# Routing every token through the expert slots instead of computing 128 of them densely, in an AdaLN, BitNet FFN, long convolution and top-2 MoE kernel

### What does this kernel compute?

```python
x = x + ffn(adaln(x))
z = depthwise_causal_conv(x, taps)
logits = einsum('bsd,de->bse', z, Wr)
w, sel = top_k(logits, 2); w = softmax(w)
gate = einsum('bsk,bske->bse', w, one_hot(sel, 8))
for e in range(8):
    out = out + gate[..., e:e+1] * (einsum('bsd,df->bsf', z, We[e]) + be[e])
x = x + out
```

### What does the change do?

The dense path (row ND) is removed with its matmuls, its accumulator, its load and its store. All tokens go through slots, of which there are now 71. Idle lanes get an index above the last token, and the scatter carries a bound that skips them. ZS holds the channels in the order in which the convolution leaves them; the rows of each expert are loaded in the same order, by four DMAs for each expert. The two stores of z have a semaphore each.

```diff
-    MT = NK - 2 + E - 1
+    MT = NK + E - 1
...
-    sp.dma_start(ACC[:], bass.AP(out.tensor, ND * D, [[OB * D, CB], [S * D, BH], [1, D]])).then_inc(acc_in, 16)
...
-    sp.dma_start(WRAW[e][:], We[e].rearrange("(k p) f -> p k f", p=P)).then_inc(w_in[1][e % (E // 2)], 16)
+    for k in range(KD):
+        sp.dma_start(WRAW[e][:, k, :], bass.AP(We.tensor, (e * D + P // NJ * k) * D, [[D, P // NJ], [NI * D, NJ], [1, D]])) \
+            .then_inc(w_in[1][e % (E // 2)], 16)
...
-    sp.wait_ge(acc_done, 2 * E)
-    sp.dma_start(bass.AP(out.tensor, ND * D, [[OB * D, CB], [S * D, BH], [1, D]]), ACC[:]).then_inc(out_done, 16)
-    sp.wait_ge(out_done, 16)
...
     pool.indirect_dma_start(x1_d, bass.IndirectOffsetOnAxis(IDS[:, m:m + 1].bitcast(U32), 0), YS[m % UN][:], None,
-                            compute_op=ALU.add).then_inc(y_out[m % UN], 16)
+                            bounds_check=TOK - 1, oob_is_err=False, compute_op=ALU.add).then_inc(y_out[m % UN], 16)
...
-    nc.scalar.copy(ZS[h][:, :, 0:D].rearrange("p s (j i) -> p s j i", j=NJ)[:, :, :, i:i + GI],
-                   bank[r % 4].rearrange("p (i j o) -> p o j i", i=GI, j=NJ)[:, ::-1]).then_inc(z_done, 1)
+    nc.scalar.copy(ZS[h][:, :, NJ * i:NJ * i + NJ * GI],
+                   bank[r % 4].rearrange("p (c o) -> p o c", o=OB)[:, ::-1]).then_inc(z_done, 1)
...
-    if r == 18:
-        act.wait_ge(zdt_done, 1)
-        nc.scalar.copy(ZDH[:].rearrange("p k m -> p (k m)"), bank[6]).then_inc(zdh_done, 1)
...
-    nc.vector.memset(CNT[:, :, ND], 0.0).then_inc(cnt_done, 1)
...
-    v(nc.vector.scalar_tensor_tensor(out=PADR[:], in0=NUM, scalar=0.5, in1=PADR[:], op0=ALU.is_lt, op1=ALU.mult))
+    v(nc.vector.tensor_scalar(PADR[:], NUM, 0.5, float(TOK + 1), ALU.is_lt, ALU.mult))
...
-    nc.vector.scalar_tensor_tensor(out=ACC[:], in0=bank[6 + n % 2], scalar=GD[:, e:e + 1], in1=ACC[:],
-                                   op0=ALU.mult, op1=ALU.add).then_inc(acc_done, 1)
...
-    for k in range(first, last):
-        for j, (zz, part) in enumerate(((ZDH, 0), (ZDH, 1), (ZDL, 0))):
-            x = nc.tensor.matmul(bank[6 + n % 2], zz[:, k, :], W2[:, where[e], part, k, :],
-                                 start=(k == 0 and j == 0), stop=(k == KD - 1 and j == 2))
...
-    if m < LATE:
-        dense(m + 1)
-    if m + 1 == LATE:
-        dense(E // 2 - 1)
-        turn_r(m + 1, (i + 1) % UN)
-    if 0 <= m - E < E // 2:
-        dense(m - E + E // 2)
```

More of the change, by code:

```diff
@@ L68, in adaln_ffn_moe @@
     PITCH = B * (S + OB)
-    ND = OB - 1
     CC = NK // 4
@@ L218, in adaln_ffn_moe @@
         b = a + UZ * ZP
-        RE, PADR = (place(n, b + MW * i, [P, MT]) for i, n in enumerate(("RE", "PADR")))
+        PADR = place("PADR", b, [P, MT])
         b += 2 * MW
-        PIDN, LIM, KEPT, ROUND = (place(n, b + 8 * i, [P, UN if i == 3 else 1]) for i, n in
-                                  enumerate(("PIDN", "LIM", "KEPT", "ROUND")))
+        LIM, KEPT, ROUND = (place(n, b + 8 * i, [P, UN if i == 2 else 1]) for i, n in
+                            enumerate(("LIM", "KEPT", "ROUND")))
         assert b + 32 <= a_h - 2 * P
@@ L226, in adaln_ffn_moe @@
         b2 = (E + 1) * (NT + 1) + 7
[L227 to L230, removed]
+        WAITS = place("WAITS", b, [P, E, NT], I32)
+        HITS = place("HITS", b + NR, [P, E, NT])
+        assert b % 8 == 0 and b2 % 8 == 0 and b + 2 * NR <= a_bd + 3 * GI * 2 * P
         a = a_h + OB * ZP
@@ L234, in adaln_ffn_moe @@
         MROW = place("MROW", a, [P, E, NT], BF16)
-        GD = place("GD", a + NR // 2, [P, E])
         a += NR // 2 + E
@@ L238, in adaln_ffn_moe @@
         a += CC * MT
-        ZDH, ZDL = (place(n, a + D * i, [P, KD, P], F32R) for i, n in enumerate(("ZDH", "ZDL")))
-        a += 2 * D
+        UPTO = place("UPTO", a, [P, E + 1, NT + 1])
+        a += b2
         TEXP, TPLC, IDG, IDS = (place(n, a + MW * i, [1 if i < 2 else P, MT], I32) for i, n in
@@ L279, in adaln_ffn_moe @@
         PIDX = [PIX[:, h:h + 1] for h in range(2)]
-        PADC = place("PADC", a + 7 * E, [P, 1])
         SG2 = [place(f"SG2{i}", a + 8 * E + 8 * i, [P, 1]) for i in range(UN)]
@@ L286, in adaln_ffn_moe @@
         a += 3 * NK
-        ACC = place("ACC", a, [P, D])
-        a += D
         assert a <= a_s + 8 * D + 5 * (D // 2) + 2 * D + FF // 2
@@ L308, in adaln_ffn_moe @@
         st_in, xw_copied, xw_v = [sem(f"st_in{i}") for i in range(2)], sem("xw_copied"), sem("xw_v")
-        z_out, z_free = sem("z_out"), sem("z_free")
+        z_out, z_free = [sem(f"z_out{h}") for h in range(2)], sem("z_free")
         ext_in = sem("ext_in")
@@ L349, in adaln_ffn_moe @@
         trz_done, zh_done, zl_done, exp_done, ys_done = (sem(n) for n in ("trz_done", "zh_done", "zl_done", "exp_done", "ys_done"))
[L350 to L354, removed]
+        VM2 = 25
         PIECES = [(0, 4), (4, 12), (12, IA), (IA, IB), (IB, IC), (IC, NI)]
@@ L360, in group, with store_z @@
             return r % NG
-        def z_rows(h):
-            return bass.AP(z_d.tensor, h * BH * S * ZW, [[OB * ZW, P], [ZW, OB], [1, ZW]])
+        def store_z(queue, h):
+            queue.dma_start(bass.AP(z_d.tensor, h * BH * S * ZW, [[OB * ZW, P], [ZW, OB], [1, ZW]]),
+                            ZS[h][:, :, 0:ZW].bitcast(I32)).then_inc(z_out[h], 16)
         def piece_of(g):
@@ L424, in adaln_ffn_moe @@
         NUMS = CC // 4
-        def listed(q):
-            return CC if q % 2 else ND
         @block.sync
@@ L631, in _ @@
             sp.wait_ge(gates_in, 1)
-            sp.dma_start(z_rows(0), ZS[0][:, :, 0:ZW].bitcast(I32)).then_inc(z_out, 16)
+            store_z(sp, 0)
+            sp.sem_inc(z_out[1], 1)
             sp.wait_ge(conv_done, NG + 7)
             load_expert(0)
-            sp.wait_ge(z_out, 16)
-            sp.wait_ge(zdt_done, 1)
+            sp.wait_ge(z_out[0], 16)
             load_expert(1)
@@ L641, in _ @@
             sp.wait_ge(slots_done, 1)
-            halves = [sp.value_load(FLAG[0:1, m:m + 1], min_val=16, max_val=32) for m in range(LATE)]
+            halves = [sp.value_load(FLAG[0:1, m:m + 1], min_val=1, max_val=17) for m in range(LATE)]
             for half in halves:
-                sp.wait_ge(z_out, half)
+                sp.wait_ge(z_out[1], half)
                 sp.sem_inc(z_free, 1)
@@ L650, in _ @@
             sp.wait_ge(first_done, 1)
-            sp.wait_ge(z_out, 32)
+            sp.wait_ge(z_out[1], 17)
             load_bias(LATE, E)
@@ L656, in _ @@
             load_expert(7)
-            sp.wait_ge(acc_in, 16)
             def rows_of(m, i, _):
@@ L886, in gather @@
                 if m == LATE:
-                    pool.wait_ge(z_out, 32)
+                    pool.wait_ge(z_out[1], 17)
                 pool.indirect_dma_start(ZR[m % UZ][:, 0:ZW].bitcast(I32), None, z_d, bass.IndirectOffsetOnAxis(IDG[:, m:m + 1].bitcast(U32), 0)) \
@@ L1064, in numbers @@
                     act.wait_ge(tab_done, q - 1)
-                for c in range(listed(q)):
+                for c in range(CC):
                     i = nc.scalar.activation(BOH[q % 2][:, c, 0, :], BOX[q % 2][:, c, :], ACT.Copy, scale=float(c + 1 + CC * (q // 2)))
-                    if c % 4 == 3 or c == listed(q) - 1:
+                    if c % 4 == 3:
                         i.then_inc(num_done, 1)
             def high(e):
-                act.wait_ge(w_in[1][e % (E // 2)], 16 * (2 + 2 * e // E))
+                act.wait_ge(w_in[1][e % (E // 2)], 16 + 16 * KD * (1 + 2 * e // E))
                 nc.scalar.copy(W2[:, where[e], 0], WRAW[e][:]).then_inc(wh_done, 1)
@@ L1100, in _ @@
                     high((r - 27) // 2)
-            act.wait_ge(z_out, 16)
             act.wait_ge(gates_in, 2)
             act.wait_ge(z_done, 2 * NG)
-            nc.scalar.dma_start(z_rows(1), ZS[1][:, :, 0:ZW].bitcast(I32)).then_inc(z_out, 16)
+            store_z(nc.scalar, 1)
             def z_high(m, i):
@@ L1388, in _ @@
             v(nc.vector.memset(MROW[:, :, 0:1], 0.0))
-            v(nc.vector.tensor_scalar(PADC[:], PIDX[0], float(OB), float(ND + 1), ALU.mult, ALU.add))
-            v(nc.vector.tensor_scalar(PIDN[:], PIDX[0], -float(ND), -float(ND + P * (NK - 2)), ALU.mult, ALU.add))
             v(nc.vector.tensor_scalar(LIM[:], PIDX[0], float(P), float(P), ALU.mult, ALU.add))
@@ L1393, in _ @@
             v(nc.vector.tensor_scalar(ROUND[:], IOSF[:, 0:UN], -1.0 / UN, (UN - 1) / UN - 0.5 + 0.5 / UN, ALU.mult, ALU.add))
-            v(nc.vector.tensor_scalar(RE[:], IOSF[:, 0:MT], float(P), PIDN[:], ALU.mult, ALU.add))
             def wide(m):
@@ L1415, in _ @@
             v(nc.vector.tensor_tensor(CNT[:].rearrange("p e n -> p n e"), OH1[:], OH2[:], ALU.add))
-            nc.vector.memset(CNT[:, :, ND], 0.0).then_inc(cnt_done, 1)
-            dve.wait_ge(cnt_done, 1)
             nc.vector.tensor_tensor_scan(CUM[:].rearrange("p e n -> p (e n)"), MROW[:].rearrange("p e n -> p (e n)"),
@@ L1464, in _ @@
```

(21 more changed lines are left out.)

### What does the profiler show before the change?

How to read it: one execution, slowest core, us unless ns; L and a number is a source line. 1 busy time by engine, 2 the same in 40 slices (tenths; PEclk the granted TensorE clock), 3 DMA queues, 4 the chain that set the end, 5 groups by cost and what they waited for, 6 DMA issues and landing times.

```text
span 833.9 us, 13284 instructions
## 1 busy us (share of the span) xinstructions
PE 740.0 (89%) x3835; PEld 489.1 (59%) x3874; DVE 542.5 (65%) x784; ACT 435.2 (52%) x716; POOL 490.4 (59%) x756
## 2 busy tenths in 40 slices
PE   1744689999999999999999799997879999999994
PEld 0111245555555555655555489985668888888883
DVE  2467989888888888758885335684553665444442
ACT  2055466778777787567776423571432343333331
POOL 1036888777877777747762320012553888888873
PEclk9986899999999999989999998998799999999997
DMA  9985136566677877537655466868965899999985
GB/s 359 387 308 171 32 77 111 117 145 140 146 150 148 165 138 149 127 80 165 140 105 114 86 125 46 278 243 286 293 109 95 150 163 168 165 167 165 167 151 76
DMA packets 224504, 133.55 MB, mean 160 GB/s; under 512 B 181090, under 2 KB 185186, under 8 KB 223282
## 3 DMA queue, kind: packets, MB, share of 16 engines
q1 hardware_dynamic: 206770, 92.17, 45.2%
q0 software_dynamic: 15456, 36.26, 23.8%
q10 hardware_dynamic: 2208, 4.28, 1.6%
HBM read 74.18 MB, written 37.52 MB: 134 GB/s over the span
## 4 chain that ended last, share of the span: by engine, by line
PE 73%; DMA 9%; SPq 7%; DVE 4%; issue 3%; POOL 2%; ACT 2%; POOLq 0%; DVEq 0%; ACTq 0%
PE PS L1847 20%; PE PS L1654 12%; PE PS L1666 12%; PE PS L1677 12%; PE PS L1731 6%; PE PS L1698 3%; PE PS L1828 3%; SPq L436 2%; DMA z_scratch<-ZS 2%; SPq L521 2%; DMA WRT<-in_Wr 2%; PE PS L1707 2%; PE PS L1689 1%; PE PS L1819 1%; DMA QyT<-Qy 1%
## 5 line engine op out<-in xcount | busy, mean ns | idle before, releaser
L1847 PE MATMUL PS<-W,ZH 128*128 x552 | 179.9, 407 | 8.8 <-DVE W L1377 8.8
L1654 PE MATMUL PS<-W,QyT 128*128 128x512 bf16 x499 | 124.8, 391 | 27.3 <-DMA QyT<-Qy 16.5
L897 POOL DMA_INDIRECT out_x<-YS,IDS x69 | 109.4, 1585 | 58.2 <-ACT YS L1125 32.0
L1125 ACT ACTIVATE YS<-YS,SG 128x512 f32<-128x512 f32 x69 | 50.0, 724 | 152.8 <-DVE YS L1574 120.8
L1666 PE MATMUL PS<-W,QyT 128*128 128x512 bf16 x500 | 121.5, 382 | 0.6
L1847 PEld LDWEIGHTS PS<-W,ZH 128*128 128x128 f32 x552 | 100.5, 192 | 28.0 <-issue 10.0
L1677 PE MATMUL PS<-W,QT 128*128 128x512 bf16 x498 | 114.7, 381 | 0.9 <-issue 0.2
L888 POOL DMA_INDIRECT ZR<-z_scratch,IDG x69 | 69.8, 1011 | 70.0 <-DVE IDG L1498 32.3
L1847 PE MATMUL PS<-W,ZL 128*128 x276 | 109.8, 398 | 0.0
L1549 DVE TENSOR_TENSOR ZL<-PS,ZH 128x512 fp32r<-128x512 f32 x69 | 47.7, 692 | 91.1 <-ACT ZH L1111 91.1
L958 ACT ACTIVATE SG<-PS,sm 128x1024 f32<-128x1024 f32 x64 | 71.3, 1114 | 60.0 <-PE PS L1654 60.0
(11 more groups left out here) (267 smaller groups left out, 1171.2 us busy)
## 6 DMA issues: line engine op xcount, KB each, us to landing
X<-in_x SPq DMA_DIRECT2D x32, 256.0 KB, 10.0
out_x<-X SPq DMA_DIRECT2D x32, 256.0 KB, 2.5
WRAW<-in_We SPq DMA_DIRECT2D x8, 1024.0 KB, 10.4
ST<-out_x SPq DMA_DIRECT2D x28, 256.0 KB, 3.6
XR<-in_x SPq DMA_DIRECT2D x20, 256.0 KB, 3.5
z_scratch<-ZS SPq DMA_DIRECT2D x1, 4112.0 KB, 16.0
z_scratch<-ZS ACTq DMA_DIRECT2D x1, 4112.0 KB, 17.3
stage<-in_w1T SPq DMA_DIRECT2D x4, 1024.0 KB, 7.8
```

What stands on the lines that cost most here:

```text
L897: pool.indirect_dma_start(x1_d, bass.IndirectOffsetOnAxis(IDS[:, m:m + 1].bitcast(U32), 0), YS[m % UN][:], None, compute_op=ALU.add).then_ ...
L1654: i = nc.tensor.matmul(GP[:, a, :], QyT[t][:, k, :], W12[:, k, o:o + CH], start=(k == 0), stop=(k == KD - 1))
L1847: x = nc.tensor.matmul(bank[i], zz[i % 2][:, k, :], W2[:, bass.ds(q, 1), part, k, :].rearrange("p o d -> p (o d)"), start=(k == 0 and n == ...
```

### How fast was the old version?

| what | value |
|---|---|
| median of 3 runs | 838.45 us (836.51 to 839.66) |
| profiled execution | 835.71 us, span 833.9 us, mean granted clock 0.958 |
| PE busy | 740.0 us (89%) |
| DVE / ACT / POOL busy | 542.5 / 435.2 / 490.4 us |
| chain that ended last | PE 73%, DMA 9%, SPq 7%, DVE 4% |
| slot matmuls (L1847) on that chain | 20% of the span |

### What happened to the run time?

Faster: a run takes 0.63% less time than it did.

The changed kernel took 832.25 us (median of 14 runs) against 837.65 us before (14 runs): ratio 0.9937, 95% interval 0.9923 to 0.9952. It is 5.3 us faster (0.0063 x 837.65).

The account below looks back on a forecast made before the run. TensorE's train of slots, 3.19 us each, was taken as the bound: 11.2 us less, 6.4 more, 2.3 and about 1 less, 1 to 3 less, some 9 less, near 829; set at 830 us, range 822 to 846.

Parts of the forecast that it names:

- 1 us off for the bound: Forecast time set a little above the sum, at 830 us instead of near 829, for what the scatter's bound may cost.
- Four late groups count, at 2.81 us each, four early ones don't: TensorE's train: removing four dense groups there saves 11.2 us; the four done during z's store and gather give nothing.
- Two slots cost 2 x 3.19 us: TensorE's train: two more slots at 3.19 us each add 6.4 us.
- The last store, that of the accumulator ACC, gives 2.3 us and about 1 us around it: Kernel's end: the store of ACC goes, saving 2.3 us of wait and an estimated 1 us around it.
- Skipped scatters land sooner, worth 1 to 3 us: Last slots, mostly idle lanes: a skipped scatter should land sooner than one of 128 rows, saving 1 to 3 us.
- Loads and stores lie beside the path: Channel order, four weight loads for an expert and separate semaphores lie beside the path; stores keep their size.
- The rival, GpSimd slowed by the bound: GpSimd's train, without slack at 3.19 us: 0.3 us more for a scatter adds 20 us, about 848 us; chance about a quarter.

### Why was the prediction right in direction and range, and which terms were off?

The prediction was a gain of some 8 us, to 830 us; the changed kernel took 832.25 us, 5.3 us less than the kernel before. The main cause of the gain is that four of the eight dense groups of matmuls had stood in TensorE's unbroken train of slots. Left out alone they shortened the train by 11.26 us and the kernel by 10.4 us; the two added slots gave 6.4 us of the train back, a net 4.88 us in the trace.

The terms of the prediction add up to 9.1 to 11.1 us less, of which it took the low end, and then 1 us off for the bound. The trace has 4.7 us less. The train is right to 0.1 us; the tail gave 1.5 us and not 4.3 to 6.3, and the train began 1.7 us later, a term put at nothing. That the forecast was as near as 2 us owes something to taking the low end and to the allowance for a bound that cost nothing. The gain of 0.63% lies just above the 0.5% that the prediction gave 0.62 of the chances, with an interval from 0.48 to 0.77%.

- **Four late groups count, at 2.81 us each, four early ones don't.** Right. Without the late ones alone the train was 11.26 us shorter; without the early ones alone the kernel took 0.9995 of its time (0.9978 to 1.0011). The early ones had run from 557 to 576 us, beside the store of z. Behind the gather the splitting of the weights held the slots up to 613 us, which the prediction does not name. Without the early groups TensorE stood idle longer, and its granted clock was 0.57 of full speed on average from 575 to 590 us, so mostly at 1.2 GHz and not at 2.4, but TensorE did not set the time there. The Trainium skill (TensorE: Matmul & The Clock Gate, Part 1) says that the clock is throttled by default and activity releases it; the trace agrees, with TensorE busy 5.3 of those 15 us. That fall of the clock was over when the train began. In the changed kernel with each expert in one load it was not, and there the train's first group and the transposes behind it took 1.6 us longer (one profile).
- **Two slots cost 2 x 3.19 us.** Right for the train: with 69 slots in the changed kernel, which still hold all tokens, it is 6.4 us shorter. The prediction stopped there. The two idle slots cost 1.5 us more in the tail, and the whole kernel took 8.2 us less without them.
- **The last store, that of the accumulator ACC, gives 2.3 us and about 1 us around it.** This step failed. SyncE's wait for the store was read as the end of the kernel, and nothing was asked about the engine that came next. GpSimd's closing drain, issued behind its last scatter, takes 6.3 to 6.6 us, and was done only 1.5 us before SyncE. With the store alone left out of the kernel before, the tail went from 11.46 to 10.0 us, 1.5 us and not 3.3.
- **Skipped scatters land sooner, worth 1 to 3 us.** They do land sooner, 2.7 us after their issue against 4.5, and alone that is worth what was said: with the bound alone in the kernel before the tail is 2.5 us shorter (9.0 us, ratio 0.9977). But it does not add to the term before it, since both are cut off where GpSimd's drain ends. In the changed kernel SyncE is through at 825.7 us and GpSimd's drain lasts to 829.0. That drain began 3.2 us behind the last bias addition, no sooner than before, because the scatter of an idle slot still waited for the last filled slot's rows to land (3.57 us) and for SyncE behind that. With the bound alone, where four idle slots and not two stood at the end, it began 2.5 us behind, and with none 2.0; that the number of idle slots makes this difference is read from these traces, not tried by itself. Together the two terms were put at 4.3 to 6.3 us and gave 1.5 us. That is most of the shortfall.
- **Loads and stores lie beside the path.** Not quite. The second store of z is on the path, and in the changed kernel it took 18.75 us instead of 17.31; the train of slots began 1.7 us later (615.41 against 613.73). With one load for each expert in the old order it took 16.6 us. In the six profiles with that load it took 16.6 to 17.4 us, in the two with the new ones 18.5 and 18.8. The four smaller loads in the new order move 272 GB/s from 542 to 548 us with the DMA engines busy all the time, the single ones 323 in the changed kernel at a busy share of 0.92. The last of them overlap the store; that this overlap is what slows it is argued, not shown, and the whole kernel's time shows no gain from the single loads (ratio 0.9931 against 0.9937). The Trainium skill (DMA: Bandwidth & Descriptors, Bandwidth) advises batches of 1 MiB and more. These loads went from 1 MiB to 256 KB, and the trace agrees in direction, but the row order changed with the size.
- **The rival, GpSimd slowed by the bound.** It had a quarter of the chances and did not occur: 1589 ns for a scatter with the bound against 1588 without, with nothing but the bound changed. GpSimd's equal period did not cost either: without the late groups the train kept 3.19 us for a slot, though nothing let GpSimd catch up. At the price that the prediction named for this rival, 848 us, it would have fallen outside the stated range of 822 to 846, so the range did not cover the quarter that it was given.

### What carries over to other kernels?

Removing the last wait of a kernel gives only the distance to the engine that finishes second, so look at every engine's closing drain before pricing it; two terms that shorten the same engine's way to the closing barrier are not to be added beyond that distance. Work fitted into a wait costs nothing while the same work in an unbroken train costs its whole length, so price each piece by where it stands. A slot for padding costs a full period even when it holds nothing: here 69 slots held all pairs of these inputs, and the two behind them cost more than the whole change had gained (8.2 us against 5.3); a fixed count of 69 would not hold for every routing.

### What did the runs show of the hardware?

- GpSimd's drain at the end of the block took 6.26 to 6.64 us in all eight profiles, and did not end when the data had landed: in the changed kernel SyncE's wait for the last landings was over by 825.7 us, the drain at 829.0. Its record begins 0.2 us before that of the last scatter and so covers that scatter's 1.55 us. VectorE's closing drain covers its last instruction too, 701 ns with a last addition of 0.69 us that begins with it. ScalarE's took 751 ns, that of TensorE's weight load queue 2,112. The Trainium skill (VectorE: DVE Perf Modes, The DRAIN you can't avoid) puts the boilerplate drains at about 12 ns on all engines. SyncE's 13 ns agree and the others differ, GpSimd's most, with 6,590 ns after and 6,529 ns before; whether the page means these drains at the end of a block is open.
- A bound on an indirect accumulating scatter of 128 rows is free in issue time (1588 and 1589 ns), and a scatter whose lanes are all skipped takes as long to issue as a full one (1.55 us in the tail in both cases). What it saves is data: it moved none and landed in 2.7 us, against 3.6 us for the last, partly filled slot and 4.8 for a full one in the tail of the changed kernel.
- GpSimd (a gather and a scatter for each slot) and TensorE ran side by side at the same period of 3.19 us for over 50 slots, and neither delayed the other.
